# The feed-forward products of the last stage done by seven block products instead of eight

### Which function is being tuned?

```python
x = L0(x, cond)     # layer norm, plus a row made from cond
x = L1(x, cond)     # gated feed-forward with quantized down weights
x = L2(x, cond)     # adapter whose weights are generated from cond
a_alpha = (t @ attn_alpha_w.T)[:, None, :]
x = x + a_alpha * _attention(_ada_rmsnorm(x, t, attn_gamma_w, attn_beta_w), W_q, W_k, W_v, W_o)
f_alpha = (t @ ffn_alpha_w.T)[:, None, :]
h = _ada_rmsnorm(x, t, ffn_gamma_w, ffn_beta_w)
out = x + f_alpha * ((silu(h @ gate_w.T) * (h @ hidden_w.T)) @ out_w.T + out_b)   # hidden width 2048
```

### Which lines change?

Stage C now takes eight tiles at a time, as two groups of four. For one block of hidden features the gate and hidden weights, each cut in two halves of the input width, are a 2x2 matrix of blocks, and the two groups' inputs, cut likewise, are another. Their product is made by seven block products of sums and differences (2 x 3 matmuls each, 42 in all) where eight stood (48 for the same 1024 tokens). There are 4 sets of 16 such units. Sums of the inputs (T1 to T4) are made on DVE, sums of the weights (S1 to S4) on POOL. Four of the seven products share banks: partial results are copied out by ACT while the bank is accumulated further, and DVE adds the copies to other banks. In a unit the down product of the first group runs as before; the second group's 16 down products follow behind the 16 units, without other matmuls between them.

The weights no longer stay in SBUF. In the first set each block's seven weights are made, split and stored in DRAM (two tensors of 0.92 MB a block); the other sets read both parts back for each unit. The output weights are split in the first 16 down products, stored, and read back as both parts (2 x 256 KB) in all later ones; they have two slots beside the units, three behind them. The residual of the second group is prepared within the units. In stage A, three of the four large weight loads wait until the first row vector has landed, and the weights' magnitudes are summed by ACT instead of DVE, with the quantization placed later. The last rounds of B that are written out start two earlier, and the preparation of all eight tiles of the first set stands in them.

```diff
--- before.py
+++ after.py
...
-LAST_ROUNDS = NT - 1
+LAST_ROUNDS = NT - 3
...
+        for j in range(J):
+            if j == 1:
+                load_x(Tile(0, 1))
+                sp.wait_ge(s_shift[0], 16)
             sp.dma_start(up_raw[:, j, :, :, :], a["up_t"][j, :, :, :, :]).then_inc(g.landed[j], 16)
...
+        def magnitude(k):
+            part = slice(k * Q // C, (k + 1) * Q // C)
+            act.wait_ge(g.parts[k], 16)
+            nc.scalar.activation(g.down_q[:, part, :].rearrange("p q d -> p (q d)"),
+                                 down_raw[k % 2][:, :, :].rearrange("p q d -> p (q d)"), ACT.Abs,
...
+    A11, A12, A22, S1, S2, S3, S4, A21 = range(8)
+    B11, B21, B22, T1, T2, T3, T4 = range(7)
+    order = (B11, T1, B21, T2, T3, T4, B22)
+    combos_in_order = (("t", 0), ("lo", B11), ("lo", T1), ("t", 1), ("lo", B21), ("lo", T2), ("t", 2), ("t", 3),
+                       ("lo", T3), ("lo", T4), ("lo", B22))
+    slots = [k % 2 if k % (2 * Q) < Q else (k - Q) % (2 * Q) % 3 for k in range(2 * Q * SETS)]
...
+        def keep_w(j):
+            for n, x in enumerate((w_hi, w_lo)):
+                sp.dma_start(g.w_dram[j, n, :, :], x[j % 2][:, :, :].rearrange("p m f -> p (m f)").bitcast(F32))\
+                    .then_inc(s_kept[j % 2], 16)
+
+        def load_w(u, parts=range(4)):
+            if 0 in parts:
+                sp.wait_ge(s["y"], used_by(u))
+            for i in parts:
+                x, m, end = (w_hi, w_lo)[i // 2], (0, 4)[i % 2], (4, 7)[i % 2]
+                sp.dma_start(x[u % 2][:, m:end, :].rearrange("p m f -> p (m f)").bitcast(F32),
+                             g.w_dram[u % Q, i // 2, :, m * KH:end * KH]).then_inc(s_w[u % 2], 16)
+
+        def load_down(k):
+            if k < Q:
+                if prior(k) >= 0:
+                    sp.wait_ge(s["d_lo"], prior(k) + 1)
+                sp.dma_start(d_raw[slot(k)][:, :], a["out_t"][k % Q, :, :]).then_inc(s_down[slot(k)], 16)
+                return
...
+                    sp.wait_ge(s_split[n], split_left + 32 * Q // 2)
+            if prior(k) >= 0:
+                sp.wait_ge(s["out"], prior(k) + 1)
+            if k % (2 * Q) == Q + 2:
+                sp.wait_ge(s["s2"], Q * (k // (2 * Q) + 1))
+            for n, x in enumerate((d_hi, d_lo)):
+                sp.dma_start(x[slot(k)][:, :].bitcast(F32), g.d_dram[k % Q, n, :, :]).then_inc(s_down[slot(k)], 16)
...
+        def keep_down(k):
+            sp.wait_ge(s["d_lo"], k + 1)
+            for n, x in enumerate((d_hi, d_lo)):
+                sp.dma_start(g.d_dram[k, n, :, :], x[slot(k)][:, :].bitcast(F32)).then_inc(s_split[slot(k)], 16)
...
+        def load_ahead(e, q):
+            n = 4 * e + q
+            if q == 0:
+                sp.wait_ge(s["u_lo"], 7 * (e + 1))
+            else:
+                sp.wait_ge(s_back, back_left + 16 * n)
+            t = 8 * e + 4 + q
+            sp.dma_start(tm[:, 0, :], g.row_dram[2, t, :].unsqueeze(0).to_broadcast([P, D])).then_inc(s_ahead, 16)
+            sp.dma_start(tm[:, 1, :], g.x3_dram[t, :, :]).then_inc(s_ahead, 16)
+
+        def store_ahead(e, q):
+            n = 4 * e + q
+            sp.wait_ge(s_summed, summed_left + 2 * (n + 1))
+            sp.dma_start(g.x3_dram[8 * e + 4 + q, :, :], tm[:, 1, :]).then_inc(s_back, 16)
...
+        def combine_w(j):
+            pool.wait_ge(s_raw, 48 * (j + 1))
+            for n, (to, x, y, op) in enumerate(((S1, A21, A22, ALU.add), (S2, S1, A11, ALU.subtract),
+                                                (S3, A11, A21, ALU.subtract), (S4, A12, S2, ALU.subtract))):
+                if n in (1, 3):
+                    pool.wait_ge(s["sw"], 4 * j + n)
+                nc.gpsimd.tensor_tensor(wf[:, to, :], wf[:, x, :], wf[:, y, :], op).then_inc(s["sw"], 1)
...
+        def second(u):
+            pool.wait_ge(s["silu2"], u + 1)
+            nc.gpsimd.tensor_tensor(s2[u % Q][:, :], s2[u % Q][:, :], g2[:, :], ALU.mult).then_inc(s["s2"], 1)
...
+        def upper(e, n):
+            m = order[n]
+            act.wait_ge(s["ada"], 8 * e + 4 if m in (B11, B21) else 8 * e + 8)
+            if e:
+                ready, count = last_use(e, m)
+                act.wait_ge(s[ready], count)
+            if m in (T1, T2, T3, T4):
+                act.wait_ge(s["t"], 4 * e + m - T1 + 1)
+            nc.scalar.activation(flat(u_hi[m][:, :, :]), flat(source[m][:, :, :]), ACT.Copy).then_inc(s["u_hi"], 1)
...
+        def copy(u, n, to):
+            act.wait_ge(s["xz"], 5 * u + (1, 3, 4)[n])
+            act.wait_ge(s[("c11", "c12", "c22")[n]], u)
+            nc.scalar.activation(to[:, :], b_x[:, :], ACT.Copy).then_inc(s["cp"], 1)
...
+        def add_gate1(u):
+            dve.wait_ge(s["xz"], 5 * u + 2)
+            if u:
+                dve.wait_ge(s["s_lo"], first_down(u - 1) + 1)
+            dve.wait_ge(s["cp"], 3 * u + 1)
+            nc.vector.tensor_tensor(g1[:, :], b_z[:, :], p1s[:, :], ALU.add).then_inc(s["c11"], 1)
+
+        def add_hidden2(u):
+            dve.wait_ge(s["y"], 2 * u + 1)
+            dve.wait_ge(s["cp"], 3 * u + 3)
+            nc.vector.tensor_tensor(s2[u % Q][:, :], b_y[:, :], u3s[:, :], ALU.add).then_inc(s["c22"], 1)
+
+        def multiply(u):
+            dve.wait_ge(s["xz"], 5 * u + 5)
+            dve.wait_ge(s["silu1"], u + 1)
+            nc.vector.tensor_tensor(g1[:, :], b_x[:, :], g1[:, :], ALU.mult).then_inc(s["prod"], 1)
+
+        def add_gate2(u):
+            dve.wait_ge(s["y"], 2 * u + 2)
+            dve.wait_ge(s["cp"], 3 * u + 2)
+            if u:
+                dve.wait_ge(s["s2"], u)
+            nc.vector.tensor_tensor(g2[:, :], b_y[:, :], u2s[:, :], ALU.add).then_inc(s["c12"], 1)
+
+        def scale(h, q):
+            dve.wait_ge(s["out"], Q * (h + 1))
+            if h % 2:
+                dve.wait_ge(s_res[q], res_left + 32 * (h + 1))
+            else:
+                dve.wait_ge(s["rb"], 4 * (4 * (h // 2) + q + 1))
+            nc.vector.tensor_tensor(al[q][:, :], b_out[q][:, :], al[q][:, :], ALU.mult).then_inc(s["ya"], 1)
+
+        def finish(h, q):
+            dve.wait_ge(s["ya"], 4 * h + q + 1)
+            nc.vector.tensor_tensor(al[q][:, :], al[q][:, :], res[q][:, :], ALU.add).then_inc(s["yx"], 1)
...
+        def first_combos(i):
+            for n in ((0, 1, 2), (3, 4, 5, 6), (7, 8, 9, 10), ())[i]:
+                combos(0, n)
...
+        def term(u, m, n, to, first):
+            if u % Q == 0:
+                pe.wait_ge(s["u_lo"], 7 * (u // Q) + order.index(n) + 1)
+            for c in range(2):
+                part = slice(c * P, (c + 1) * P)
+                pairs = ((w_hi, u_hi), (w_hi, u_lo), (w_lo, u_hi))
+                for i, (w, x) in enumerate(pairs):
+                    done = nc.tensor.matmul(to[:, :], w[u % 2][:, m, part], x[n][:, c, :], start=first and c + i == 0,
+                                            stop=c == 1 and i == 2, skip_group_check=not first)
+            return done
+
+        def down(k):
+            pe.wait_ge(s["s_lo"], k + 1)
+            if k < Q:
+                pe.wait_ge(s["d_lo"], k + 1)
+            else:
+                pe.wait_ge(s_down[slot(k)], landed(k))
+            for q in range(4):
+                if k % Q == 0 and k:
+                    pe.wait_ge(s["ya"], 4 * (k // Q - 1) + q + 1)
+                done = product3(nc, b_out[q][:, :], [x[slot(k)][:, q * P:(q + 1) * P] for x in (s_hi, s_lo)],
+                                [x[slot(k)][:, :] for x in (d_hi, d_lo)], k % Q == 0, k % Q == Q - 1)
             done.then_inc(s["out"], 1)

...
-                    if t.static and t.off == 0:
-                        pe.wait_ge(g.split_lo, earlier + j + 1)
-                    for v, what, dst, free in ((0, "gate", b_gate, "silu"), (1, "hid", b_hid, "prod")):
-                        wait(pe, s[free], t, Q, j)
-                        if v and t.static and t.i == 0 and j == 0:
-                            pe.wait_ge(last.s["ya"], NT)
-                        for c in range(C):
-                            done = product3(nc, dst[:, :], [w[:, j, v, c, :] for w in (w_hi, w_lo)],
-                                            [u[t.slot(2)][:, c, :] for u in (u_hi, u_lo)], c == 0, c == C - 1)
-                        done.then_inc(s[what], 1)
-                if t.exists or j == 0:
...
-        first_transpose(GROUP - 1)
-        last.tensor(first_rounds[2])
-        run(pe, body)
+                u, k = Q * e + j, 2 * Q * e + j
+                if e == 0:
+                    pe.wait_ge(s["w_lo"], j + 1)
+                else:
+                    pe.wait_ge(s_w[u % 2], w_left + 64 * ((u - Q) // 2 + 1))
+                if u:
+                    pe.wait_ge(s["prod"], u)
+                term(u, A11, B11, b_x, True).then_inc(s["xz"], 1)
+                if u:
+                    pe.wait_ge(s["c11"], u)
+                term(u, A12, B21, b_z, True).then_inc(s["xz"], 1)
+                if e + 1 < SETS and 2 <= j <= 9:
```

(279 more changed lines are left out.)

557 lines of the change are left out of this document (249 added, 308 removed).

### Where does the old version spend its time?

How to read it: one execution, slowest core, us unless ns; L and a number is a source line. 1 busy time by engine, 2 the same in 40 slices (tenths; PEclk the granted TensorE clock), 3 DMA queues, 4 the chain that set the end, 5 groups by cost and what they waited for, 6 DMA issues and landing times.

```text
span 2771.4 us, 36698 instructions
## 1 busy us (share of the span) xinstructions
PE 2678.0 (97%) x13296; PEld 2065.8 (75%) x13296; DVE 1228.4 (44%) x2035; ACT 1026.5 (37%) x1915; POOL 709.0 (26%) x698
## 2 busy tenths in 40 slices
PE   4899999999999969999999998999999999999998
PEld 3676767767677747777777776888888888888887
DVE  3743343443434457777777773322222222222222
ACT  3122222222221156666666664423232323333321
POOL 1111121111212134444444442212112111212112
PEclk7999999999999989999999998999999999999999
DMA  6456666566663231121121123221212212121221
GB/s 252 111 139 162 171 154 171 138 164 172 154 170 82 54 129 58 58 71 62 57 72 61 57 71 124 69 65 50 80 55 67 66 57 76 46 80 47 88 68 46
DMA packets 293236, 268.33 MB, mean 97 GB/s; under 512 B 210353, under 2 KB 210353, under 8 KB 291185
## 3 DMA queue, kind: packets, MB, share of 16 engines
q1 hardware_dynamic: 292704, 265.82, 33.4%
q10 hardware_dynamic: 400, 0.72, 0.1%
HBM read 207.57 MB, written 42.14 MB: 90 GB/s over the span
## 4 chain that ended last, share of the span: by engine, by line
PE 92%; DVE 2%; DMA 2%; ACT 1%; issue 1%; POOL 1%; SPq 0%; DVEq 0%; ACTq 0%; POOLq 0%
PE bank L135 26%; PE bank L137 25%; PE bank L136 25%; PE bank L1104 4%; PE bank L691 4%; PE bank L679 2%; PE bank L1142 1%; PE bank L1163 1%; PE bank L1179 1%; DMA c_d_raw<-in_out_t 1%; PE bank L1601 1%; DMA a_hq_t<-a_h_q 1%; PE bank L669 0%; DMA a_early_feature_w<-in_feature_w 0%; DVE a_up_lo L516 0%
## 5 line engine op out<-in xcount | busy, mean ns | idle before, releaser
L135 PE MATMUL bank<-a_up_hi,a_h_hi 128*128 128x512 f32 x1024 | 416.7, 407 | 8.9 <-DVE a_h_lo L541 3.7
L135 PE MATMUL bank<-c_u_hi,c_w_hi 128*128 128x512 f32 x1024 | 403.8, 394 | 0.0
L137 PE MATMUL bank<-c_u_hi,c_w_lo 128*128 128x512 f32 x1024 | 401.2, 392 | 0.0
L137 PE MATMUL bank<-a_up_hi,a_h_lo 128*128 128x512 f32 x1024 | 401.2, 392 | 0.0
L136 PE MATMUL bank<-c_u_lo,c_w_hi 128*128 128x512 f32 x1024 | 401.1, 392 | 0.0
L136 PE MATMUL bank<-a_up_lo,a_h_hi 128*128 128x512 f32 x1024 | 400.4, 391 | 0.0
L1502 DVE TENSOR_TENSOR c_prod<-bank,c_prod 128x512 f32<-128x512 f32 x128 | 88.6, 692 | 642.3 <-PE bank L137 642.3
L1384 POOL TENSOR_TENSOR c_d_lo<-c_d_raw,c_d_hi 128x512 fp32r<-128x512 f32 x128 | 164.8, 1288 | 780.3 <-ACT c_d_hi L1428 780.3
L523 DVE TENSOR_TENSOR a_hidden<-bank,a_hidden 128x512 f32<-128x512 f32 x128 | 88.5, 691 | 472.1 <-PE bank L137 472.1
L135 PEld LDWEIGHTS bank<-a_up_hi,a_h_hi 128*128 128x128 f32 x1024 | 193.5, 189 | 103.7 <-issue 53.7
L395 ACT ACTIVATE a_hidden<-bank 128x512 f32<-128x512 f32 x128 | 76.5, 598 | 438.1 <-PE bank L137 426.9
(11 more groups left out here) (188 smaller groups left out, 4586.9 us busy)
## 6 DMA issues: line engine op xcount, KB each, us to landing
a_ring<-in_gen_t SPq DMA_DIRECT2D x128, 512.0 KB, 4.6
c_d_raw<-in_out_t SPq DMA_DIRECT2D x128, 256.0 KB, 2.9
gen_dram<-a_stage SPq DMA_DIRECT2D x128, 128.0 KB, 5.0
a_x<-in_x SPq DMA_DIRECT2D x32, 256.0 KB, 4.4
a_raw_up_raw<-in_up_t SPq DMA_DIRECT2D x4, 2048.0 KB, 19.8
x_dram<-a_x SPq DMA_DIRECT2D x32, 256.0 KB, 3.0
b_first_adapter<-gen_dram SPq DMA_DIRECT2D x16, 512.0 KB, 3.8
b_adapter<-gen_dram SPq DMA_DIRECT2D x16, 512.0 KB, 3.9
```

The source lines that it names most:

```text
L135: nc.tensor.matmul(out, a[0], b[0], start=first, stop=False)
L137: return nc.tensor.matmul(out, a[1], b[0], start=False, stop=last)
```

### How long did it take before?

| what | value |
|---|---|
| time, median of 3 (lowest to highest) | 2771.17 us (2768.12 to 2771.66) |
| the profiled execution: its time / its span | 2773.2 / 2771.4 us |
| PE busy | 2678.0 us (97%) |
| DVE / ACT / POOL busy | 1228.4 / 1026.5 / 709.0 us (44 / 37 / 26%) |
| share of the chain of waits that is PE | 92% |
| mean granted TensorE clock | 0.982 of full speed |
| bytes moved by DMA | 268.33 MB, mean 97 GB/s |
| PSUM to SBUF copies of 128x512: ACT / DVE add or multiply | 598 / 692 ns |
| POOL tensor_tensor of 128x512 | 1288 ns |

### What was predicted before the run?

It took stage C to be bound by TensorE and summed 2771 - 90 (matmuls) + 10 (ends of sets) + 10 (reads behind the units) + 10 (start of C) - 10 (stage A) = 2701 us, between 2676 and 2736.

### Did it help?

Change in run time: +2.4%.

The kernel became slower: 2838.4 us (median of 4 runs, 2837.33 to 2840.62) against 2770.5 us, a ratio of 1.0242 with a 95% interval of [1.0228, 1.0256]. 2701 us had been predicted.

The account below looks back on a forecast made before the run.

Parts of the forecast that it names:

- 384 matmuls fewer give 90 us, all on the path: Stage C: 6 of 48 matmuls removed in each of 64 units, at 0.233 us each, save 90 us.
- Within the units TensorE stays fed: Stage C's units, 12.5 us each: new ACT copies and DVE passes of about 0.7 us have other matmuls beside them.
- Ends of sets cost 10 us: End of each set's units: the down product waits some 2.5 us for split and freed banks, 4 times, 10 us.
- reads behind the units 10 us: Down products behind the units: output weights and next set's weights, read at 354 GB/s, cost 10 us over three sets.
- The passage from stage B to stage C costs 10 us: Start of stage C: 25 more 128x1024 passes on DVE and ACT, where PE already idled 11 us, cost 10 us.
- Stage A gives back 10 us: Stage A's start, 37 us of idle PE: the earlier row vector and unloaded DVE save some 10 us.
- The way to the slower side was a byte rate of 97 GB/s: Behind the units: reads at only 97 GB/s stretch 64 down products from 2.74 to 5.3 us, 2851 us; slower 0.04.

### Why was the prediction wrong?

The main cause of the outcome is a ring of waits in the first set of units (a unit is one block of 128 hidden features for eight tiles), where the block weights and the output weights are made, split and stored. SyncE (SP) gave out the load of the next output weights only after VectorE (DVE) had split the next block weights, and behind the stores; ScalarE (ACT) stood before that load ahead of its copy of the next unit's first product; and the next weights were split behind that copy. A turn took 18.0 us against 12.5 us of matmuls. With nothing but that load moved to the head of the unit the kernel took 2775.0 us instead of 2838.4; with nothing but ScalarE's rounding of the output weights moved behind a later copy it took 2777.5 us. Either cut takes away 61 to 63 of the 68 us that the kernel lost. With the load moved the kernel is about as fast as before the change (1.0024 of its time); the forecast gain went into the reads behind the units, the passage between the stages and the first two units, which the sum had too small or not at all.

- *384 matmuls fewer give 90 us, all on the path.* Right: a unit's work fell from 13.94 to 12.55 us, 89 us over 64 units, wherever nothing else held it up.
- *Within the units TensorE stays fed.* This step failed. It held for three sets of four. Only the length of the new passes beside a unit was counted, and by that measure all fits (in the first set ACT was busy for 6.9, DVE for 6.2 and POOL for 8.1 us a unit), but the order of the queues of the first set was left out, which has its own loads, stores and splits. The copy that TensorE needs was there in ScalarE's program, with an instruction ahead of it that waited for a transfer. The first set's 16 units took 282 us (1706.80 to 1988.92) in place of 16 x 12.55 - 2.74 = 198 (the first unit of a set has no down product); 66 of these 84 us are the ring, for with the load moved to the head the same units took 216 us. The rest is mostly the first two units, where ScalarE's second copy stood behind the rounding of the following unit's block weights, which came late.
- *Ends of sets cost 10 us, reads behind the units 10 us.* The first came as counted: the waits for the last product's split and for the freed banks are 1.4 and 0.9 us a set. The second was mis-sized. The reads were counted by their mean rate of 354 GB/s; what hurt was a burst of eight residual transfers in 3.7 us, which the sum left out: one down product in each set waited 3.9 to 4.4 us behind it. All waits for output weights were 21 us, and after a long one the matmuls came 0.43 us apart instead of 0.23 (from 2025.2 to 2027.9 us, behind a wait of 4.39 us, the granted clock was 0.50 of full speed). The 17 down products behind a set took 55.5 to 58.2 us (in the first set 1988.92 to 2046.02) where 17 x 2.74 = 46.6 were due, about 42 us more in four sets. With these residuals and the next set's weights spread over the down products, on top of the early load, the kernel took 2753.8 us instead of 2775.0: 21 us came back.
- *The passage from stage B to stage C costs 10 us.* Mis-sized. Stage C's first matmul came at 1706.80 us instead of 1689.40 although stage A had ended 9 us sooner (its last transposition of the quantized tile went out at 963.09 instead of 971.91 us): 26 us. The 25 new passes of 128x1024 that were counted are 18 in the trace (7 on ACT, 11 on DVE), so it was not their number. By the trace PE waits there for POOL's normalization, 9.06 us at the longest, and POOL for DVE's sums, which stand behind the preparation's passes and the products that they hold up. No run took this apart.
- *Stage A gives back 10 us.* Right: 9 us. PE's longest wait at the start, for ScalarE's normalized tile, fell from 24.2 to 14.6 us. No run separated the row vector from the unloaded DVE.
- *The way to the slower side was a byte rate of 97 GB/s.* Its time, 2851 us, was near, its mechanism was wrong: behind the units, around the longest wait, the queues moved 375 GB/s, and in the first set 272 GB/s once the order was changed. That it came near was luck.

The sum as measured: -89 (products), +84 (units of the first set), +42 (down products behind the sets), about +9 (units of the later sets, 14 us above the bare products, less 5 us by which the kernel before was above its own), +26 (passage), -9 (start) is +63, against 64 between the two spans.

The lines of the kernel after on the passage, from PE, then ACT, DVE and POOL:

```profile
1694.54 1.12 PE L1129 MATMUL bank<-keep_ident,b_prob 128*128 128x128 f32 x4 [9.06 <-POOL b_prob L877]
...
1684.98 0.63 ACT L922 ACTIVATE b_prob<-b_shifted 128x512 f32<-128x512 f32 x1 [4.73 <-DVE b_shifted L1038]
...
1684.86 1.68 DVE L1718 TENSOR_TENSOR c_tm<-c_uf,c_tm 128x1024 f32<-128x1024 f32 x1
1686.59 1.62 DVE L1723 TENSOR_TENSOR c_u_lo<-c_uf,c_u_hi 128x1024 fp32r<-128x1024 f32 x1
1688.13 1.75 DVE L1723 TENSOR_TENSOR c_u_lo<-c_tm,c_u_hi 128x1024 fp32r<-128x1024 f32 x1
1689.80 1.74 DVE L1723 TENSOR_TENSOR c_u_lo<-c_uf,c_u_hi 128x1024 fp32r<-128x1024 f32 x1
1691.46 0.68 DVE L1116 TENSOR_TENSOR b_y_alpha<-bank,b_alpha 128x512 f32<-128x512 f32 x1
1692.07 0.67 DVE L1056 TENSOR_REDUCE b_total<-b_prob 128x4 f32<-128x512 f32 x1
...
1693.44 1.04 POOL L877 TENSOR_TENSOR b_prob<-b_prob,b_inv 128x512 f32<-128x512 f32 x1
```

ScalarE had written `b_prob` by 1685.6 us. The sum over it that POOL and then PE need began 6.5 us later, behind four passes of the preparation and one of stage B.

### What carries over to other kernels?

Where each engine runs a fixed program, adding up each engine's work is not enough: follow one token of work around the programs, from a queue's wait over the landing to the engine that stands before it, and see whether the path comes back to that wait; where that ring is longer than the work of the busiest engine, its length is the period. Ask for a load as soon as its buffer is free, ahead of stores and of loads that wait for something, and let no engine stand before a transfer right ahead of work that another engine needs now. Of transfers ask how many bytes stand in the queue ahead of the one that is waited for, not only how many go by in the mean.

### What did the runs show of the hardware?

The 16 DVE subtractions of 128x1792 float32 from two SBUF tensors took 2.02 us at their shortest and 2.86 us in the median. One that ran while POOL was idle (from 1719.28 us) took 2.03 us; in the ring, where POOL's passes on SBUF ran beside them, they took 2.86 to 2.89 us. A POOL addition that took 1.28 us elsewhere took 2.99 us where it began 0.16 us after the shortest of them. The Trainium skill, "SBUF — State Buffer", section on two separate sides, says that a DVE instruction with two SBUF inputs and a GpSimd instruction that reads SBUF share a pair of ports as an exclusive lock: whichever starts first has it for its whole length, and the other waits. These numbers agree with it; no run took one engine away.

Between 1995 and 2025 us the queues moved 375 GB/s (DMA share 1.03), and 403 GB/s was the highest of its 10 us windows: the limit estimated from the kernel before, 390 GB/s, was about right. The output weights that were asked for behind 2 MB of residuals landed 9 us later. The Trainium skill, "DMA: Bandwidth & Descriptors", section on queues, rings and completion order, says that each DMA engine takes the descriptors of a ring in their order, which agrees: the residuals had been given out on the same queue just before. To give out one transfer kept SP's queue busy for 0.3 to 1.5 us in the ring, and seven of them were 4.5 us of a turn.
